# Query rotation on GpSimd from a ScalarE copy, and later contexts loaded between the weights

### What is the reference?

```python
x = x + tanh(g_xattn[0]) * attention(ctx, ctx, ln(x))       # one head, softmax(q k / sqrt(128)) v
x = x + tanh(g_ffn[0]) * (ln(x) @ W0 + b0 + lora(ln(x)))    # LoRA factors mixed by a gate per element
x = x + tanh(g_xattn[1]) * rope_attention(ln(x), ctx)       # below
x = x + tanh(g_ffn[1]) * (ln(x) @ W_base.T + b_base + experts(ln(x)))
# rope_attention: 32 query heads, 8 key heads, head size 16
q = ln(x) @ Wq;  k = ctx @ Wk;  v = ctx @ Wv
q = q * cos + rotate_half(q) * sin                          # rotate_half(x) = (-x2, x1)
k = k * cos + rotate_half(k) * sin
out = (softmax(q k^T / 4) v) @ Wo
```

### What does the change do?

The rotation of the queries: ScalarE copies the bank into `qr`, and GpSimd does both products and both sums. The bank is free after the copy. GpSimd waits for each of its products before the next step.

```diff
-            def q_add(s):
-                pool.wait_ge(on["q_prod"], 2 * (s + 1))
+            turned = [0]
+
+            def turn_op(ins):
+
+                turned[0] += 1
+                ins.then_inc(on["turn_step"], 1)
+                pool.wait_ge(on["turn_step"], turned[0])
+
+            def rotate_queries(s):
+
+                pool.wait_ge(on["q_prod"], s + 1)
+                pool.wait_ge(on["trig_done"], 2)
+                pool.wait_ge(on["sin_signed"], 2)
+                a, b = (qr[:, j].rearrange("p (n d) -> p n d", d=DH) for j in range(2))
+                turn_op(pool.tensor_tensor(b, a, rope_rows(rope_sin, s, [P, H, DH]), ALU.mult))
+                turn_op(pool.tensor_tensor(a, a, rope_rows(rope_cos, s, [P, H, DH]), ALU.mult))
                 a, b = (qr[:, j].rearrange("p (n h d) -> p h n d", h=2, d=DH // 2) for j in range(2))
                 pool.tensor_tensor(a[:, 0], a[:, 0], b[:, 1], ALU.add).then_inc(on["qo_ready"], 1)
                 pool.tensor_tensor(a[:, 1], a[:, 1], b[:, 0], ALU.add).then_inc(on["qo_ready"], 1)
+                pool.wait_ge(on["qo_ready"], 2 * (s + 1))
 
...
+            def queries_copy(s):
+
+                act.wait_ge(*filled_at(f"Q_{s}"))
+                if s:
+                    act.wait_ge(*filled_at(f"QN_{s - 1}"))
+                copy(qr[:, 0].rearrange("p (r g d) -> p g r d", g=G, r=REP),
+                     bank_of(f"Q_{s}")[:].rearrange("p (g r d) -> p g r d", g=G, r=REP)).then_inc(on["q_prod"], 1)
+
...
-            def q_products(s):
-
-                dve.wait_ge(*filled_at(f"Q_{s}"))
-                if s:
-                    dve.wait_ge(*filled_at(f"QN_{s - 1}"))
-                q = bank_of(f"Q_{s}")[:].rearrange("p (g r d) -> p g r d", g=G, r=REP)
-                for j, table in enumerate((rope_cos, rope_sin)):
-                    dve.tensor_tensor(qr[:, j].rearrange("p (r g d) -> p g r d", g=G, r=REP), q,
-                                      rope_rows(table, s, [P, G, REP, DH]), ALU.mult).then_inc(on["q_prod"], 1)
 
```

```diff
             load_context(1)
+            sp.dma_start(lora_a_nat, lora_a).then_inc(on["lora_a_in"], 16)
             load_x(2)
             load_context_turned(2)
             load_context(2)
-            sp.dma_start(lora_a_nat, lora_a).then_inc(on["lora_a_in"], 16)
             sp.dma_start(shared_ab[:], shared).then_inc(on["shared_in"], 16)
             sp.dma_start(w0_raw[:], w0).then_inc(on["w0_in"], 16)
             sp.dma_start(lora_b_t, lora_b).then_inc(on["lora_b_in"], 16)
+            sp.dma_start(wq_raw[:], wq).then_inc(on["wq_in"], 16)
+            load_x(3)
+            load_context_turned(3)
+            load_context(3)
             sp.dma_start(gbias[:, 0], bias0.unsqueeze(0).to_broadcast([P, D])).then_inc(on["bias_in"], 16)
             sp.dma_start(gbias[:, 1], b_base.unsqueeze(0).to_broadcast([P, D])).then_inc(on["bias_in"], 16)
-            sp.dma_start(wq_raw[:], wq).then_inc(on["wq_in"], 16)
-            load_x(3)
             load_x(4)
+            load_context_turned(4)
+            load_context(4)
             sp.dma_start(wo_raw[:], wo).then_inc(on["wo_in"], 16)
             load_x(5)
             sp.dma_start(wb_raw[:], w_base).then_inc(on["w_base_in"], 16)
             sp.dma_start(ag_s[:], moe_a).then_inc(on["moe_a_in"], 16)
             sp.dma_start(mb_raw[:], moe_b).then_inc(on["moe_b_in"], 16)
+            load_context_turned(5)
+            load_context(5)
             load_x(6)
             load_x(7)
-            load_context_turned(3)
-            load_context(3)
-            load_context_turned(4)
-            load_context(4)
-            load_context_turned(5)
-            load_context(5)
             load_context_turned(6)
+            load_context(6)
             load_context_turned(7)
-            load_context(6)
             load_context(7)
```

The lists of steps of all engines and the order of the banks are changed with it. TensorE's list from its start to the first queries:

```diff
             keys_values(0)
             normalized(0, 0)
             keys_values(1)
+            keys_on_rows(0)
             scores0(0)
-            keys_on_rows(0)
+            lora_a_effective(0)
+            normalized(0, 1)
             keys_values(2)
-            normalized(0, 1)
+            scores0(1)
+            lora_a_effective(1)
+            shared_product()
+            context0(0)
+            normalized(0, 2)
+            lora_a_effective(2)
+            lora_b_effective(0)
+            scores0(2)
+            lora_a_effective(3)
+            context0(1)
+            keys_values(3)
+            lora_b_effective(1)
             keys_on_rows(1)
-            context0(0)
-            scores0(1)
-            normalized(0, 2)
-            lora_a_effective(0)
-            keys_values(3)
-            context0(1)
-            shared_product()
-            lora_a_effective(1)
             normalized(1, 0)
-            scores0(2)
-            lora_a_effective(2)
+            context0(2)
             keys_values(4)
             normalized(1, 1)
-            lora_b_effective(0)
-            lora_a_effective(3)
-            context0(2)
-            lora_b_effective(1)
+            normalized(0, 3)
+            scores0(3)
             lora_down(0)
             ffn0(0)
-            normalized(0, 3)
             ffn0_lora(0)
+            context0(3)
             normalized(1, 2)
-            scores0(3)
+            normalized(0, 4)
             ffn0(1)
-            normalized(0, 4)
             ffn0_lora(1)
+            scores0(4)
             normalized(2, 0)
-            scores0(4)
             normalized(0, 5)
-            context0(3)
+            normalized(1, 3)
```

The lists of the other engines, the rest of TensorE's and the order of the normalized tiles (`XN_ORDER`) are rearranged in the same way; no product, copy or load is added or left out besides those above. On ScalarE, all high parts of `w0` and `wq` come before `normalize(1, 0)`; on GpSimd, the list starts so:

```diff
@@ GpSimd @@
             ln_scale(0, 0)
             ln_scale(0, 1)
             k_add(0)
+            k_add(1)
             ln_scale(0, 2)
-            k_add(1)
             k_add(2)
+            w0_low(0)
+            w0_low(1)
+            w0_low(2)
+            wq_low(0)
             ln_scale(1, 0)
+            w0_low(3)
+            ln_scale(1, 1)
             k_add(3)
-            ln_scale(1, 1)
-            w0_low(0)
+            ln_scale(0, 3)
             bias_by_gate(0)
-            w0_low(1)
+            wq_low(1)
+            wq_low(2)
+            wq_low(3)
             add_bias(1, 0)
...
```

More of the change, by code:

```diff
@@ L452, in _ @@
[L452 to L458, removed]
             wo_low(1)
-            ln_scale(2, 2)
-            add_bias(1, 5)
             wo_low(2)
             wo_low(3)
+            rotate_queries(0)
+            ln_scale(2, 1)
+            ln_scale(1, 4)
+            w_base_low(0)
+            add_bias(1, 3)
+            add_bias(1, 4)
+            ln_scale(1, 5)
@@ L464, in _ @@
+            bias_by_gate(1)
+            w_base_low(1)
+            w_base_low(2)
+            ln_scale(2, 2)
+            w_base_low(3)
+            add_bias(1, 5)
             ln_scale(2, 3)
-            q_add(2)
+            rotate_queries(1)
             ln_scale(1, 6)
+            ln_scale(1, 7)
+            rotate_queries(2)
             add_bias(1, 6)
+            k_add(4)
+            outputs_lo(0)
+            rotate_queries(3)
             ln_scale(2, 4)
-            k_add(4)
-            ln_scale(1, 7)
+            ln_scale(2, 5)
@@ L471, in _ @@
+            rotate_queries(4)
+            outputs_lo(1)
             add_bias(1, 7)
-            q_add(3)
-            outputs_lo(0)
-            ln_scale(2, 5)
+            k_add(5)
             ln_scale(3, 0)
-            k_add(5)
-            q_add(4)
             add_bias(3, 0)
-            outputs_lo(1)
+            ln_scale(3, 1)
+            rotate_queries(5)
+            outputs_lo(2)
             ln_scale(2, 6)
-            ln_scale(3, 1)
+            ln_scale(2, 7)
             k_add(6)
-            q_add(5)
@@ L484, in _ @@
-            outputs_lo(2)
-            ln_scale(2, 7)
+            outputs_lo(3)
+            rotate_queries(6)
+            k_add(7)
             ln_scale(3, 2)
-            k_add(7)
-            q_add(6)
+            ln_scale(3, 3)
+            rotate_queries(7)
+            outputs_lo(4)
+            expert_operand_lo(0)
             add_bias(3, 1)
[L490 to L493, removed]
+            ln_scale(3, 4)
+            add_bias(3, 2)
@@ L670, in _ @@
             rope_trig()
+            gates_tanh()
             xt0_copy(0)
-            gates_tanh()
             normalize(0, 1)
+            key_blocks(0)
             value_heads(0)
-            key_blocks(0)
+            value_heads(1)
             exp0(0)
-            value_heads(1)
+            aeff_high(0)
             xt0_copy(1)
             normalize(0, 2)
-            key_blocks(1)
             value_heads(2)
+            exp0(1)
+            aeff_high(1)
+            w0_high(0)
+            w0_high(1)
@@ L682, in _ @@
             xt0_copy(2)
-            exp0(1)
-            aeff_high(0)
+            aeff_high(2)
+            w0_high(2)
+            beff_high(0)
+            wq_high(0)
+            w0_high(3)
+            wq_high(1)
+            aeff_high(3)
+            wq_high(2)
+            exp0(2)
+            wq_high(3)
```

(393 more changed lines are left out.)

340 lines of the change are left out of this document (129 added, 211 removed).

### Where does the old version spend its time?

The page is one execution under the profiler, slowest core; times in us unless marked ns, Lnnn a source line. Parts: engine busy times, 40 slices in busy tenths (PEclk is TensorE's granted clock), DMA queues, the critical chain, the costliest instruction groups (busy, mean ns, idle before and its releaser), DMA issues.

```text
span 263.1 us, 5031 instructions
## 1 busy us (share of the span) xinstructions
PE 231.0 (88%) x1708; PEld 168.1 (64%) x1708; DVE 193.0 (73%) x475; ACT 123.2 (47%) x273; POOL 112.7 (43%) x196
## 2 busy tenths in 40 slices
PE   4950079999999899999999999889999999999982
PEld 4840048587878685586776676566766756766860
DVE  6650008979799998799699795996968988447661
ACT  3860006977725235624624407364357563563330
POOL 4420006999999542631341332351513425523340
PEclk9995559999999999999999999999999999999998
DMA  6999922112100000000000000000010101010121
GB/s 255 403 375 397 402 97 82 42 40 72 50 2 0 1 2 0 2 0 4 0 0 2 5 0 0 2 0 2 0 44 1 40 2 40 2 40 0 42 81 41
DMA packets 6649, 16.93 MB, mean 64 GB/s; under 512 B 992, under 2 KB 992, under 8 KB 5856
## 3 DMA queue, kind: packets, MB, share of 16 engines
q1 hardware_dynamic: 6336, 16.60, 17.0%
q10 hardware_dynamic: 288, 0.01, 0.1%
HBM read 14.51 MB, written 2.10 MB: 63 GB/s over the span
## 4 chain that ended last, share of the span: by engine, by line
PE 64%; DVE 16%; SPq 7%; DMA 5%; issue 5%; ACT 0%; DVEq 0%
PE bank L1464 34%; PE bank L1455 5%; DVE NM L1086 5%; DMA ct<-in_ctx_t 5%; PE bank L1591 5%; PE bank L1604 5%; PE bank L1525 4%; PE bank L1574 4%; SPq L264 3%; PE bank L1618 2%; PE bank L1518 2%; PE bank L1512 2%; PE bank L1596 1%; DVE H L971 1%; DVE X L1026 1%
## 5 line engine op out<-in xcount | busy, mean ns | idle before, releaser
L646 ACT ACTIVATE PT<-bank 128x512 f32<-128x512 f32 x64 | 33.2, 604 | 33.1 <-PE bank L1596 33.1
L1086 DVE TENSOR_REDUCE NM<-bank 128x4 f32<-128x512 f32 x64 | 40.3, 680 | 0.8 <-PE bank L1574 0.8
L1525 PE MATMUL bank<-wkv,ct 128*128 128x256 f32 x64 | 17.2, 416 | 19.8 <-DMA ct<-in_ctx_t 17.7
L386 POOL TENSOR_TENSOR ve<-mv,eps_t 128x1 f32<-128x1 f32 x32 | 6.6, 206 | 59.1 <-DVE mv L1007 59.1
L586 ACT ACTIVATE XN<-X,shift,rstd 128x512 f32<-128x512 f32 x32 | 25.9, 813 | 8.0 <-POOL shift L388 7.7
L1026 DVE SCALAR_TENSOR_TENSOR X<-bank,small,X 128x512 f32<-128x512 f32 x24 | 17.9, 746 | 14.7 <-PE bank L1464 13.9
L1525 PEld LDWEIGHTS bank<-wkv,ct 128*128 128x128 f32 x64 | 12.7, 208 | 21.9 <-DMA ct<-in_ctx_t 17.9
L399 POOL TENSOR_TENSOR X<-X,gbias 128x512 f32<-128x512 f32 x16 | 20.5, 1288 | 12.5 <-ACT XN L586 12.5
L1464 PE MATMUL bank<-wo_s,HC 128*128 128x512 f32 x96 | 24.5, 404 | 0.4 <-issue 0.4
L1464 PE MATMUL bank<-wq_s,H 128*128 128x512 f32 x96 | 24.5, 404 | 0.2 <-issue 0.2
L1464 PE MATMUL bank<-w_s,H 128*128 128x512 f32 x96 | 24.2, 401 | 0.0
(11 more groups left out here) (142 smaller groups left out, 467.1 us busy)
## 6 DMA issues: line engine op xcount, KB each, us to landing
X<-in_x SPq DMA_DIRECT2D x8, 256.0 KB, 15.7
ct<-in_ctx_t SPq DMA_DIRECT2D x8, 256.0 KB, 4.1
C<-in_ctx SPq DMA_DIRECT2D x8, 256.0 KB, 4.6
out<-X SPq DMA_DIRECT2D x8, 256.0 KB, 2.0
PT<-in_lora_a SPq DMA_DIRECT2D x1, 1024.0 KB, 7.7
w_raw<-in_w SPq DMA_DIRECT2D x1, 1024.0 KB, 10.0
PT<-in_lora_b SPq DMA_DIRECT2D x1, 1024.0 KB, 12.0
wq_raw<-in_wq SPq DMA_DIRECT2D x1, 1024.0 KB, 15.4
```

The costliest lines, as they stand in the source:

```text
L646: act.activation(PT[:, 2 * (n % TILES) + n // TILES], bank_of(f"S2_{s}_{n}")[:], ACT.Exp).then_inc(on["exp1_done"], 1)
L1086: dve.tensor_reduce(NM[:, s % 2, gp, :, 2 * m:2 * m + 2].rearrange("p g r -> p r g"), bank_of(f"S1_{s}_{n}")[:].rearrange("p (r g t) -> p ...
L1525: mm = pe.matmul(bank[:, 0:2 * P], ct[:, s % TBUF, c], wkv[:, c], start=(c == 0), stop=(c == KC - 1))
```

### What were the times without the change?

| what | value |
|---|---|
| time of the profiled execution | 264.86 us |
| its span in the trace | 263.1 us |
| TensorE matmul busy (PE) | 231.0 us (88%) |
| VectorE busy (DVE) | 193.0 us (73%) |
| ScalarE busy (ACT) | 123.2 us (47%) |
| GpSimd busy (POOL) | 112.7 us (43%) |
| TensorE waiting for `ct` / for `wkv` | 17.7 us, once / 2.0 us, once |
| `X` plus bias on POOL, 128x512, x16 | 1288 ns each |
| `H` high part on ACT, 128x512 | 599 ns |
| a load of `X`, `ct` or `C` / of `w0`, `lora_a`, `lora_b`, `wq`, `wo` or `w_base` | 256 KB / 1024 KB |
| loads of `wkv`, `shared`, `moe_a`, `moe_b`, a bias | 512, 320, 276, 256, 128x512 broadcast (256) KB |

### What happened to the run time?

The kernel now needs 6.8% less time.

The changed kernel takes 247.91 us, the median of 4 runs (245.73 to 248.59), beside 265.58 us for the kernel before (4 runs, 265.17 to 265.94). The ratio is 0.932, with a 95% interval of 0.926 to 0.938: 17.7 us less. The profiled execution took 247.84 us, with a span of 246.0 us.

What follows compares the result with a forecast made beforehand. TensorE, busy 231.0 of 263.1 us, was taken to set the end, with the large loss in the early wait for element 3's turned context. Sum: 265.6 - 17.5 + 4.5 = 252.6 us; predicted 252.5 us, range 246.5 to 260.

Steps and rivals of the forecast that it cites:

- The forecast of the loads' arrival: Load queue: element 3's turned context lands near 23 us instead of about 34.5, element 4's near 27 us.
- The forecast of what follows: TensorE after the early hole: first feed-forward product of element 0 starts at 31 to 34 us, 16 to 19 us earlier.
- The charge for new waits: TensorE, while the pipeline fills and at the rotations: 4 to 5 us of new waits, as GpSimd was already dense.
- the first term: Early load hole: 17.5 us taken off, for the first feed-forward product starting 16 to 19 us earlier.
- the second: New TensorE waits in pipeline filling and at the rotations: 4.5 us added to the time.
- 11 was the forecast: VectorE: moving the rotation takes 8 x 1.37 us = 11 us of work off it.
- The strongest way to a slower kernel: GpSimd's list delays scales and rotated queries; TensorE waits about 2 us per rotation, half clock longer: 267 us; slower, chance 0.05.
- some of this loss to stay: TensorE behind the hole: eight key and value matmuls took 3.78 us against 1.80 later; part of this would remain.

### Why was the prediction right: the hole in the loads closed, and two errors partly cancelled?

**The main cause.** The gain of 17.7 us (265.58 to 247.91 us) comes mostly from the order of the load queue. Before, the turned context of element 3 stood behind all of the weights and was there at 34.5 us; TensorE waited 17.7 us for it and then ran at half clock. With the new load order alone, and the old lists and rotation, the kernel took 253.29 us beside 265.05 us: 11.8 us. With the old load order put back into the changed kernel it took 258.47 us: 10.6 us worse. With only element 3's context moved up, to a place where it arrived at 27.4 us, it took 259.02 us beside 266.38 us.

**The forecast of the loads' arrival held, in part by luck.** By the bytes up to and with it (34.5 us x 7.6 / 11.6 MB = 22.6 us), element 3's context was to land near 23 us; in the kernel with the new load order alone TensorE stopped waiting for it at 23.05 us. That it came so close is luck: with the old load order put back into the changed kernel it came at 36.5 us, where the kernel before had it at 34.5 us, and with only this context moved up the same sum gives 24.0 us (8.1 MB) where 27.4 us was measured.

**The forecast of what follows was 3 to 5 us too early.** I put the first feed-forward products at 31 to 34 us, 16 to 19 us sooner. The first split products, LoRA's, start at 36.4 us, 13.7 us sooner than at 50.1 us; the feed-forward product itself, which I had taken them for, starts at 37.9 us. I reckoned with the chain through the low parts of w0 and wq and the normalizations, and left out TensorE's own work ahead of them. It does 230.1 - 200.0 = 30.1 us of matmuls before 36.4 us and is busy for 13.89 of the 15 us from 20 to 35 us: the hole is full. One wait of 1.6 us is left, from 33.9 to 35.5 us, and I had not reckoned with its cause either: the load of wo, pushed back behind contexts that must wait for a free buffer, reaches ScalarE at 33.8 us, and a copy that TensorE needs stands behind wo in ScalarE's list. By the bytes alone wo (10.1 MB up to and with it) would have landed at 30 us.

**The charge for new waits was not paid.** I charged 4 to 5 us for waits in the filling of the pipeline, behind GpSimd's list, and at the rotations. The 1.6 us above is the longest new wait, and it is not GpSimd's. Instead the stretch from the first split product to the end became 3.4 us shorter, 209.6 us where it was 213.0 us. Of that, 2.2 us is matmul work that the new list does earlier (202.2 us were left at that point before, 200.0 us now), and 1.2 us is less idle time. The span moved by 13.7 + 3.4 = 17.1 us; the sum 17.5 - 4.5 = 13.0 us had the first term 3.8 us too large and the second of the wrong sign, 7.9 us off. The two errors worked against each other, so it is in part luck that the forecast of 252.5 us came within 5 us of the measured time.

**The lists did what I left out.** With new loads and new lists but the rotation on VectorE, the kernel took 248.03 us; with new loads and old lists 253.29 us. So the rearranged lists are worth 5.3 us by these medians. With old loads, the new lists and the rotation together are worth 6.6 us (265.05 to 258.47 us). The traces explain part of it: the old lists leave a wait of 4.6 us for element 3's context, which the new ones fill with other elements' work and LoRA's factors, and from the first split product to the end it is 210.5 us with the new ones and 212.2 us with the old. The two profiled executions differ by only 1.4 us in span (250.3 and 248.9 us), each at one end of its runs. That of the rotation on VectorE is the slowest of its four, and its trace shows most of the reason: wo reached ScalarE at 35.0 us, TensorE's wait was 2.6 and not 1.6 us, the granted clock fell to 0.50 from 37 to 39 us, and the first split products began at 38.4 us, 2.0 us later than in the changed kernel. Whether this margin at wo makes all of the variation stays open; the kernel before varied as much (263.88 to 267.54 us in seven runs).

**The rotation was a red herring for the gain, and a risk.** VectorE's busy time fell by 8.2 us (193.0 to 184.8; 11 was the forecast). The 16 products had taken 10.9 us, but the rest of its work grew by 2.7 us, 1.4 us of it in the eight steps that scale the attention output (6.9 to 8.3 us); why is not shown. ScalarE's busy time rose by 5.6 us (5) and GpSimd's by 22.0 us (21); the way of the queries grew by 1.8 us. With the rotation back on VectorE the changed kernel took 248.03 us, the same. VectorE was not what TensorE waited for, so its relief bought nothing. The strongest way to a slower kernel, GpSimd holding back rotated queries and scales, was a real one: the rotation on GpSimd in the kernel before, old loads and old lists, cost 5.9 us (271.0 beside 265.05 us). TensorE waited 2.0 us for the first rotated queries and 2.2 us for a normalization whose scale GpSimd made only after the second rotation. In the changed kernel the new lists put other products there: from 60 to 100 us TensorE is busy for 39.93 of 40 us, with GpSimd at 30.73 us.

**The clock came back when the hole was closed.** TensorE's granted clock was 0.50 from 20 to 35 us before, 1.2 of 2.4 GHz, and eight matmuls of keys and values took 3.78 us behind the idle time. They took 3.78 us again behind a wait of 10.0 us with the old loads put back, 3.40 us behind one of 4.6 us with the new loads alone, and 1.73 us in the changed kernel, which has no wait there. The Trainium skill ("TensorE: Matmul & The Clock Gate", Part 1) says that "the default state is throttled, and activity releases the throttle"; the traces agree: in the kernel before the granted clock was 0.50 from 20 to 39 us and 1.00 from 39 us on, with TensorE at work again since 34.5 us. I had expected some of this loss to stay; none of it did at this place. A loss of the same size stands at the very start, though. The first eight matmuls of keys and values took 1.97 us in the profiled execution of the kernel before and 3.58 to 3.75 us in those of all six others, the changed kernel included. The kernel with only the rotation moved, which has the old loads and lists, is one of the six, so the loads and the lists are not the cause, and what is stays open. The granted clock of these rows reads 1.00 in five of the six and 0.50 in one.

### What carries over to other kernels?

When every engine stands idle while one queue moves data at full rate, look for the transfer that ends the idle time and count the bytes ahead of it. That forecasts its arrival at a new place in the queue to within a few us: 0.5 us off in one kernel here, 3.4 us in another. Then ask what the moved loads push back, and which of them must wait for a free buffer: here it was wo, which left the last wait of 1.6 us. The gain is bounded by the bottleneck engine's own work ahead of the new start, so add that up as well. Taking work off an engine that nobody waits for brings nothing, and putting it on a slower engine with a longer way is only free where the bottleneck's list has other work at that point.

### What did the runs show of the hardware?

- GpSimd took 1.28 to 1.29 us (medians) for a product of 128x512 float32 values with two inputs, with one factor broadcast; VectorE took 0.68 to 0.69 us out of the bank, a ratio of 1.9. The Trainium skill ("GPSIMD Engine Reference", section 3.1, Elementwise) gives a ratio of 1.96 for an addition of 2048 fp32 elements; the trace is close to it. The broadcast cost nothing visible: the sum of `X` and the bias, without one, took 1.32 us.
- TensorE's clock fell behind a wait of 2.6 us. In the changed kernel with the rotation back on VectorE, TensorE waited from 34.15 to 36.71 us; the granted clock was 0.50 from 37 to 39 us, and eight products that take 1.1 us in the changed kernel took 2.0 us.
- What I had not expected is how exactly the later part repeats once its start is moved: 213.0, 213.0 and 212.2 us from the first split product to the end, from starts at 50.1, 44.1 and 38.1 us, and 209.7 and 209.6 us in the changed kernel with old and new loads, from 47.9 and 36.4 us.
